# A software pipeline over the layer-norm tiles of an eight-core transformer layer

## The diff under test

The body of a tile is cut in three: a front (load, memset, sum, square, six small VectorE operations), the square root with the operation behind it, and a back (normalised tile, transposes, copy to the stage). The front of tile j is now recorded before the back of tile j-1, and before the projections of the group that tile j-1 completes; the square root of tile j comes behind them. Projections, stores and router are the same code, moved into a function. The number of operations and their sizes stay.

```diff
-        for g in range(A_NG):
-            st_sl = g % 2
-            for tt in range(4):
-                j = g * 4 + tt
-                ...
-            stage_rdy = [g_toks[-1]]
+        tile_info = {}
+        pending = None
+
+        def emit_tile_front(j):
+            sl = j % 3
+            c0 = sl * 8
+            ldt = sch.emit("sync", lambda e, j=j, sl=sl: e.dma_start(
+                out=xb[sl], in_=xf[j * 128:(j + 1) * 128, :]),
+                waits=xb_free[sl], inc=s_ld, inc_k=16)
+            ms_tok = sch.emit("vector", lambda e, c0=c0: e.memset(
+                stats[:, c0:c0 + 2], 0.0), inc=s_v)
+            sm_tok = sch.emit("scalar", lambda e, sl=sl, c0=c0: e.activation(
+                junk, xb[sl], AF.Identity, accum_out=stats[:, c0:c0 + 1]),
+                waits=[ldt, ms_tok], hard_waits=list(junk_free[0]), inc=s_s)
+            sq_tok = sch.emit("scalar", lambda e, sl=sl, c0=c0: e.activation(
+                junk, xb[sl], AF.Square, accum_out=stats[:, c0 + 1:c0 + 2]),
+                hard_waits=[sm_tok], inc=s_s)
+            junk_free[0] = [sq_tok]
...
+            rec_tok = sch.emit("vector", lambda e, c0=c0: e.reciprocal(
+                stats[:, c0 + 5:c0 + 6], stats[:, c0 + 4:c0 + 5]),
+                hard_waits=[t8], inc=s_v)
+            tile_info[j] = dict(sl=sl, c0=c0, rec=rec_tok)
+
+        def emit_sqrt_nm(j):
+            ti = tile_info[j]
+            c0 = ti["c0"]
+            sst_tok = sch.emit("scalar", lambda e, c0=c0: e.activation(
+                stats[:, c0 + 6:c0 + 7], stats[:, c0 + 5:c0 + 6], AF.Sqrt),
+                waits=[ti["rec"]], inc=s_s)
+            nm_tok = sch.emit("vector", lambda e, c0=c0: e.scalar_tensor_tensor(
+                stats[:, c0 + 7:c0 + 8], stats[:, c0 + 2:c0 + 3], -1.0,
+                stats[:, c0 + 6:c0 + 7], op0=ALU.mult, op1=ALU.mult),
+                waits=[sst_tok], inc=s_v)
+            ti["nm"] = nm_tok
+
+        def emit_tile_back(j):
...
+            xn_tok = sch.emit("scalar", lambda e, sl=sl, c0=c0, xsl=xsl: e.activation(
+                xn[xsl], xb[sl], AF.Identity,
+                scale=stats[:, c0 + 6:c0 + 7], bias=stats[:, c0 + 7:c0 + 8]),
+                waits=[ti["nm"]] + list(xn_free[xsl]), inc=s_s)
+            xb_free[sl] = [xn_tok]
...
+            tr_tok = sch.emit("tensor", do_tr,
+                              waits=[xn_tok, const_tok] + list(tr_free[0]),
+                              inc=s_t)
+            xn_free[xsl] = [tr_tok]
+            ev_tok = sch.emit("vector", lambda e, st_sl=st_sl, tt=tt: e.tensor_copy(
...
+                waits=[tr_tok] + list(stage_free[st_sl] if tt == 0 else ()), inc=s_v)
+            tr_free[0] = [ev_tok]
+            ti["ev"] = ev_tok
+
+        def emit_group_projs(g):
+            nonlocal fm_i, tm_i, rt_free, sp_tok_last
             st_sl = g % 2
+            stage_rdy = [tile_info[g * 4 + 3]["ev"]]
...
+        sp_tok_last = None
+        for j in range(A_NG * 4):
+            emit_tile_front(j)
+            if pending is not None:
+                emit_tile_back(pending)
+                if pending % 4 == 3:
+                    emit_group_projs(pending // 4)
+            pending = j
+            emit_sqrt_nm(j)
+        emit_tile_back(pending)
+        emit_group_projs(A_NG - 1)
```

More of the change, by code:

```diff
@@ L458, in build_nc @@
         stgfm_i = 0
-        junk_free = ()
+        junk_free = [()]
+        tr_free = [()]
         INV_D = 1.0 / D
-        for g in range(A_NG):
-            st_sl = g % 2
-            g_toks = []
-            for tt in range(4):
-                j = g * 4 + tt
[L467 to L535, removed]
-            stage_rdy = [g_toks[-1]]
@@ new lines, in build_nc @@
+        tile_info = {}
[15 more added lines that the diff above has]
+            junk_free[0] = [sq_tok]
+            sch.emit("vector", lambda e, c0=c0: e.tensor_scalar_mul(
+                stats[:, c0 + 2:c0 + 3], stats[:, c0:c0 + 1], INV_D),
+                waits=[sq_tok])
+            t5 = sch.emit("vector", lambda e, c0=c0: e.tensor_scalar_mul(
+                stats[:, c0 + 3:c0 + 4], stats[:, c0 + 1:c0 + 2], INV_D), inc=s_v)
+            t6 = sch.emit("vector", lambda e, c0=c0: e.tensor_mul(
+                stats[:, c0 + 4:c0 + 5], stats[:, c0 + 2:c0 + 3], stats[:, c0 + 2:c0 + 3]),
+                hard_waits=[t5], inc=s_v)
+            t7 = sch.emit("vector", lambda e, c0=c0: e.tensor_sub(
+                stats[:, c0 + 4:c0 + 5], stats[:, c0 + 3:c0 + 4], stats[:, c0 + 4:c0 + 5]),
+                hard_waits=[t6], inc=s_v)
+            t8 = sch.emit("vector", lambda e, c0=c0: e.tensor_scalar(
+                stats[:, c0 + 4:c0 + 5], stats[:, c0 + 4:c0 + 5], EPS, None, op0=ALU.add),
+                hard_waits=[t7], inc=s_v)
+            rec_tok = sch.emit("vector", lambda e, c0=c0: e.reciprocal(
+                stats[:, c0 + 5:c0 + 6], stats[:, c0 + 4:c0 + 5]),
+                hard_waits=[t8], inc=s_v)
+            tile_info[j] = dict(sl=sl, c0=c0, rec=rec_tok)
@@ new lines, in emit_tile_back, with do_tr @@
+        def emit_tile_back(j):
+            ti = tile_info[j]
+            sl, c0 = ti["sl"], ti["c0"]
+            tt = j % 4
+            st_sl = (j // 4) % 2
+            xsl = j % 2
+            xn_tok = sch.emit("scalar", lambda e, sl=sl, c0=c0, xsl=xsl: e.activation(
[3 more added lines that the diff above has]
+            xb_free[sl] = [xn_tok]
+            def do_tr(e, xsl=xsl):
+                r = None
+                for dc in range(8):
+                    r = e.transpose(tr_ps[:, dc * 128:(dc + 1) * 128],
+                                    xn[xsl][:, dc * 128:(dc + 1) * 128], idb_sb)
+                return r
+            tr_tok = sch.emit("tensor", do_tr,
[3 more added lines that the diff above has]
+            ev_tok = sch.emit("vector", lambda e, st_sl=st_sl, tt=tt: e.tensor_copy(
+                xnT_stage[st_sl].rearrange("p (dc t) -> p dc t", dc=8)[:, :, tt * 128:(tt + 1) * 128],
+                tr_ps.rearrange("p (dc t) -> p dc t", dc=8)),
+                waits=[tr_tok] + list(stage_free[st_sl] if tt == 0 else ()), inc=s_v)
+            tr_free[0] = [ev_tok]
+            ti["ev"] = ev_tok
@@ L592, in build_nc @@
                 stgtm_free[sti] = [stok]
-            sp_tok = None
             if g < OWN_G:
@@ L648, in build_nc @@
                         hard_waits=[r13], inc=s_v)
-            stage_free[st_sl] = [sch.tok(s_t)] + ([sp_tok] if sp_tok else [])
+            stage_free[st_sl] = [sch.tok(s_t)] + ([sp_tok] if g < OWN_G else [])
+        sp_tok_last = None
[9 more added lines that the diff above has]
+        emit_group_projs(A_NG - 1)
         wf_tok = sch.tok(s_v)
@@ L655, in build_nc @@
                 a2_ps[0:8, 0:128], wfull_sb[:, j * 8:(j + 1) * 8], idf_sb),
-                waits=[wf_tok] + list(tr_free), inc=s_t)
+                waits=[wf_tok] + list(tr_free[0]), inc=s_t)
             ev = sch.emit("vector", lambda e, j=j: e.tensor_copy(
@@ L659, in build_nc @@
                 waits=[t_tok], inc=s_v)
-            tr_free = [ev]
+            tr_free[0] = [ev]
         qh1_sb = qh2_sb = None
```

## The program it belongs to

```python
def reference(qz, U, V, Wr, rb, W1, W2, W3, Ws1, Ws2, Ws3):
    x = qz                                   # (2, 8192, 1024) f32
    xn = layernorm(x)                        # (x - mean) / sqrt(var + 1e-5)
    # attention-like term: 16 heads of 64
    zu = (xn @ U.T * 0.03125), zv = (xn @ V.T * 0.03125)
    qh = sigmoid(einsum('bcsr,bctr->bcst', zu, zv))
    g1 = einsum('bcst,bctr->bcsr', qh, zv)
    g2 = einsum('bcst,bcsr->bctr', qh, zu)
    attn = (g1 @ U + g2 @ V) * 0.03125
    # 8 experts, the best 2 weighted by a softmax, and one shared expert
    logits = xn @ Wr * 0.03125
    w_full = top2_softmax(logits, logits + rb)
    h = (xn @ W1[e]) * silu(xn @ W3[e])      # H = 2048
    ffn = sum_e w_full[e] * (h @ W2[e]) + (xn @ Ws1 * silu(xn @ Ws3)) @ Ws2
    return x + attn + ffn
```

## Baseline

| | before |
|---|---|
| time | 11745.06 us, median of 2 runs (11569.29 to 11920.82) |
| profiled execution's own time | 11569.29 us |
| its span, slowest of 8 cores | 11567.5 us (the cores: 11284.0 to 11567.5 us) |
| TensorE matmul busy | 9601.0 us (83%), mean granted clock 0.821 |
| ScalarE busy | 4734.9 us (41%) |
| VectorE busy | 1297.2 us (11%) |
| chain that ended last | PE 53%, ACT 29%, another core or an unknown queue 9%, DVE 3%, issue 3%, DMA 2% |

### Its profile

One profiled execution on the slowest core, in us unless ns is written; L12 is line 12 of the kernel. 1 busy time (PEld: TensorE's weight loads), 2 busy tenths in 40 slices (PEclk: granted clock), 3 DMA queues, 4 the chain that ended last, 5 costly groups with the idle time before them and its releaser, 6 DMA issues.

```text
span 11567.5 us, 93419 instructions; the slowest of 8 cores (11284.0 to 11567.5 us)
## 1 busy us (share of the span) xinstructions
PE 9601.0 (83%) x35632; PEld 3003.4 (26%) x35632; DVE 1297.2 (11%) x2145; ACT 4734.9 (41%) x4795; POOL 24.4 (0%) x50
## 2 busy tenths in 40 slices
PE   2000656669999999999999999999999999999997
PEld 1000222221111222121122221122444444444433
DVE  1000332220000000000000000000222222222121
ACT  0000111114776999597589995696000010010000
POOL 0000000000000000000000000000000000000000
PEclk6555777775776999597599995699999999999987
DMA  9999122221000000000000000000233323333223
GB/s 118 111 113 113 59 66 66 66 66 28 17 15 10 17 17 17 9 20 14 9 17 17 17 17 15 10 17 15 88 95 91 99 88 99 102 87 95 86 86 109
DMA packets 726797, 635.32 MB, mean 55 GB/s; under 512 B 279256, under 2 KB 611160, under 8 KB 720736
## 3 DMA queue, kind: packets, MB, share of 16 engines
q1 hardware_dynamic: 718976, 507.69, 15.8%
q0 software_dynamic: 7392, 121.65, 9.6%
HBM read 671.24 MB, written 197.13 MB: 75 GB/s over the span
## 4 chain that ended last, share of the span: by engine, by line
PE 53%; ACT 29%; another core or an unknown queue 9%; DVE 3%; issue 3%; DMA 2%; ACTq 0%; SPq 0%; DVEq 0%
ACT arena_b L740 27%; PE ps L213 9%; PE ps L714 9%; PE ps L219 9%; PE ps L733 9%; PE ps L258 8%; PE ps L547 4%; PE ps L574 4%; DMA arena_f<-xf 1%; DVE arena_f L276 1%; ACT arena_b L506 1%; ACT arena_f L474 1%; ACT arena_f L477 1%; PE ps L523 1%
## 5 line engine op out<-in xcount | busy, mean ns | idle before, releaser
L740 ACT ACTIVATE arena_b<-ps 128x1024 bf16<-128x1024 f32 x4096 | 4181.7, 1024 | 1164.2 <-PE ps L733 996.2
L714 PE MATMUL ps<-arena_b 128*64 128x512 bf16 x8192 | 2975.2, 451 | 8.9 <-ACT arena_b L740 6.8
L733 PE MATMUL ps<-arena_b 64*128 64x512 bf16 x8192 | 2891.7, 439 | 38.9 <-ACT arena_b L740 26.7
L228 ACT ACTIVATE arena_b<-ps 128x1024 bf16<-128x1024 f32 x288 | 294.9, 1024 | 2927.4 <-PE ps L219 2927.3
L523 PE MATMUL ps<-idb_sb,arena_b 128*128 128x128 bf16 x512 | 64.7, 306 | 1592.5 <-ACT arena_b L506 1566.1
L714 PEld LDWEIGHTS ps<-arena_b 128*64 128x64 bf16 x8192 | 609.9, 115 | 2155.3 <-issue 2150.1
L213 PE MATMUL ps<-arena_b 128*128 128x512 bf16 x4608 | 1104.7, 395 | 45.3 <-DMA arena_b<-w3b 18.7
L258 PE MATMUL ps<-arena_b 128*128 128x512 bf16 x4608 | 1049.0, 392 | 50.2 <-DVE arena_b L231 47.7
L219 PE MATMUL ps<-arena_b 128*128 128x512 bf16 x4608 | 1073.4, 387 | 0.0
L733 PEld LDWEIGHTS ps<-arena_b 64*128 64x128 bf16 x8192 | 471.2, 97 | 2124.6 <-issue 2118.2
L474 ACT ACTIVATE arena_f<-arena_f 128x1024 f32<-128x1024 f32 x64 | 67.6, 1056 | 1868.9 <-DMA arena_f<-xf 1764.8
(11 more groups left out here) (71 smaller groups left out, 1253.2 us busy)
## 6 DMA issues: line engine op xcount, KB each, us to landing
arena_b<-w2b SPq DMA_DIRECT2D x128, 1024.0 KB
arena_b<-w1b SPq DMA_DIRECT2D x128, 512.0 KB
arena_b<-w3b SPq DMA_DIRECT2D x128, 512.0 KB
arena_f<-xf SPq DMA_DIRECT2D x80, 512.0 KB
w1b<-w POOLq DMA_DIRECT2D x8, 4096.0 KB, 449.7
w2b<-w POOLq DMA_DIRECT2D x8, 4096.0 KB, 488.4
w3b<-w POOLq DMA_DIRECT2D x8, 4096.0 KB, 526.9
zu_fm<-arena_b SPq DMA_DIRECT2D x16, 1024.0 KB, 4.4
```

Source lines behind the costliest of these rows:

```text
L228: si_tok = sch.emit("scalar", lambda e, pp=pp, wsl=wsl: e.activation(sl_sb[wsl], ps3[pp], AF.Silu), waits=[mm_tok] + sl_free[wsl], inc=s_s)
L714: r = e.matmul(qh_ps[p0:p0 + 64, sgg * 512:(sgg + 1) * 512], tmbuf[sl][:, t * 64:(t + 1) * 64], A_sb2[tp2][b][:, sg * 512:(sg + 1) * 512], ...
L733: r = e.matmul(psc[b][:, sg * 512:(sg + 1) * 512], fmbuf[r0:r0 + 64, t * 128:(t + 1) * 128], ownbuf[r0:r0 + 64, sgg * 512:(sgg + 1) * 512] ...
L740: sig_tok[(t, b)] = sch.emit("scalar", lambda e, b=b, tp2=tp2: e.activation(A_sb2[tp2][b], psc[b], AF.Sigmoid), waits=[sc_tok] + list(last ...
```

## On the chip

The kernel now needs 1.5% less time.

The changed kernel takes 11470.63 us (median of 14 runs, 11348.09 to 12058.22), the kernel before 11604.62 us (median of 13 runs, 11489.41 to 12208.85). The ratio of the times is 0.9854, with a 95% interval from 0.9792 to 0.9916: faster, by 0.8% to 2.1%. Whether the gain is under or over 2% is not settled by it.

The account below looks back on a forecast made before the run. TensorE's idle gap of about 38 us between phase A's groups was to shrink to 31; fifteen groups at 7.5 us save 113 us of 11,569 us, the rest untouched. Predicted 11,460 us, range 11,320 to 11,650 us.

Parts of the forecast that it names:

- The gap would be 31 instead of 38 us: Phase A, between groups' projections: load 6.6, three tiles of 6.1, next tile's statistics 2.5, last scaling, transpose and eviction 3.5.
- The load to the first sum: Phase A, gap between groups: a load claimed to take 6.6 us of the 31 us.
- a tile: Phase A, gap: sum and square 2.5, scaling 1.25, transpose and wait 1.2, eviction, small product and memset 1.1; together 6.1 us.
- the last stretch to the matmuls: Phase A, gap's end: statistics of the next group's first tile 2.5 us, last scaling, transpose and eviction 3.5 us.
- 7.5 us a group, 113 us in fifteen: Phase A: each group saves 7.5 us of TensorE's gap; fifteen groups save 113 us, 1.0% of 11,569 us.
- The stretch up to 1145 us: Phase A's start: set by the casts of the weights, which hold the transfers for 1016 us; claimed to stay.
- The way to a slower kernel: Group 0: fifth tile's load held some 290 us by casts; 11,750 us if stores lag; slower by over 2%: 0.05.

## Looking back

### Why the prediction was right, and which terms were off

The forecast was 11,460 us with a range of 11,320 to 11,650, by a sum of 113 us (1.0%) saved in phase A. Measured were 11470.63 us and a ratio of 0.9854 (0.9792 to 0.9916). That the time was met within 11 us is in part luck: the sum started from one run of 11,569 us, 35 below the median of 11604.62, and took off 21 us less than the 134 by which the medians differ, and these two errors cancel in part.

**The main cause.** The time went out of the gap between two groups of projections, in which TensorE has only transposes to do. The change takes the first tile's load and statistics out of it and lets the other tiles overlap. The gap fell from 38.4 us (core 1 before) to 30.1 (core 5 after), the period of a plain group from 96.7 and 97.8 by turns to 88.8, and the 14 periods from group 1 to group 15 from 1411 to 1282 us (medians): 129 us. The strips start 132 us earlier, and the medians of the whole kernel differ by 11604.62 - 11470.63 = 134 us. The experts' matmuls take as long as before (3092.5 and 3091.9 us on core 5).

**The gap would be 31 instead of 38 us: right, by terms that were close.** The forecast added up one load, three tiles, the statistics of the next group's first tile and a last scaling, transpose and eviction, and this is the chain that the trace shows, with 30.1 us. The load to the first sum took 7.2 us (6.6 forecast), a tile 5.65 to 5.77 (6.1), the last stretch to the matmuls 5.7 (2.5 + 3.5). Within a tile the way is also the one forecast: sum and square, scaling, transpose, eviction, and then the small memset behind the eviction, for which ScalarE stood idle 1.6 us before the next sum (at 1731.64).

**7.5 us a group, 113 us in fifteen: too small.** The run shows 129 us in fourteen periods, 9.2 each by the medians. Where the groups before took 96.7 and 97.8 us by turns, it is 8.5 for plain and 8.4 for router groups. The rest is that the gap of the kernel before was read from one boundary, where the first sum started 6.55 us after the store; on other cores it was up to 8.2 us, and the period up to 99. The fifteenth boundary, from the first group to the second, lies in the casts and gave nothing.

**What the overlap and what the move over the boundary are worth.** The prediction added them up as one sum and did not ask whether they overlap. With the tiles of a group overlapped and nothing moved over the boundary, 14 periods were 100 us shorter; with load and statistics of the first tile moved and no overlap, 101 to 117 (median 114); with both, 129. Each alone gives most of the whole, and in plain groups the move alone reached the same 88.8 us, to which TensorE's clock contributes (last section). The reason is a place in ScalarE's order: the change puts sum and square of the next group's first tile ahead of the last scaling of this group. There are then again four sums in the gap. With only that one order turned, the last scaling first, a group took 85.4 us and the 14 periods were 171 us shorter than before. The load alone, issued before the projections, gave 82 us: it removes 6.8 us from each plain group and nothing from router groups.

**The stretch up to 1145 us, in which the casts of the weights hold the transfers, stays: right.** On core 5 the first sum behind it started at 1152.53 us in the changed kernel and at 1154.87 in the kernel before.

**The way to a slower kernel, the fifth tile's load caught by the casts for 290 us, 11,750 us: the load was caught, for 48 us, and it cost nothing in the end, as the forecast thought.** The load took 47.8 us instead of 8, and group 0's projections started 42 us later (94.4 against 52.8). 290 us is what a store of 1 MB took in the middle of the casts (69.14 to 357.65 on core 5 before). The load is half as large and was issued at 40.70, when the first casts had just been issued (from 37.98 on); which of the two made it shorter is not tested. Its delay went on through group 0's stores (on core 5 the last was issued at 993 us instead of 954), but that store landed when the casts were over, at 1151 and 1154 us in the two kernels, and the next load with it. The Trainium skill, page "DMA: Bandwidth & Descriptors", section "Queues, rings and completion order", says that each DMA engine goes round between the queues that have work, a packet at a time. The trace agrees in kind: a 512 KB load beside the casts took 47.8 us, much more than 8, and yet it landed some 1,060 us before the casts ended.

**What is open.** The ratio's centre, 1.46% or 169 us, lies above the 129 to 134 us that the traces show; 134 us are 1.2% and inside the interval. The rest can be chance: core spans move in steps of about 108 us (last section), and in the one profiled execution of each both kernels had 5129 to 5345 us in the strips. How much the strips can hide is seen where only the overlap was put in: the kernel took 11321.95 us, 302 less than the one before beside it, with a phase A only 100 us shorter.

### What to carry to other kernels

In a program with in-order engines, count what stands between a group's last store and its next matmul on the real path, before and after, place by place: two remedies for the same wait do not add up, and a prefetched item that is queued ahead of the current group's last step takes its place on the path. Record the last step of the current group first, then the next group's prefetch, then the long work that is to cover it; here this made phase A another 42 us shorter, though the whole kernel was not shown to gain by it. A load that waits only behind stores in its own queue is the cheapest thing to move, and here it gave 82 of the 129 us by itself.

### What the runs showed that was not expected

**The clock decides how much of a gap comes back.** At the start of a group's projections TensorE runs at the low level (0.50, 1.2 GHz) for a while, and how long varies. Two boundaries of the kernel before, core 1, follow each other: behind a gap of 38.43 us the projections start at 1705.72 and the period is 96.67 us, behind one of 38.38 they start at 1802.34 and it is 97.78. In the changed kernel, core 0 has a gap of 30.66 us (projections from 1657.03) and core 7 one of 29.45 (from 1653.37), and both have a period of 88.7. The first and the next 3 us of each (window, its length, busy us of PE, PEld, DVE, ACT and POOL, granted clock, DMA share, GB/s), before:

```profile
1705.72:1708.72 3.00, 3.00 (x8) 1.07 (x9) 0.00 (x0) 0.00 (x0) 0.00 (x0) 0.52 0.00 0
1708.72:1711.72 3.00, 3.00 (x16) 1.34 (x15) 1.38 (x2) 0.00 (x0) 0.00 (x0) 1.00 0.00 0
1802.34:1805.34 3.00, 3.00 (x8) 1.05 (x9) 0.00 (x0) 0.00 (x0) 0.00 (x0) 0.50 0.03 5
1805.34:1808.34 3.00, 3.00 (x10) 1.12 (x9) 0.69 (x1) 0.00 (x0) 0.00 (x0) 0.62 0.00 0
```

and after, core 0 and then core 7:

```profile
1660.03:1663.03 3.00, 3.00 (x16) 1.35 (x15) 1.38 (x2) 0.00 (x0) 0.00 (x0) 1.00 0.00 0
1656.37:1659.37 3.00, 3.00 (x11) 1.16 (x10) 0.69 (x1) 0.00 (x0) 0.00 (x0) 0.67 0.00 0
```

The matmuls come at the slow rate for 2.9 us in one case and for 5.0 to 5.4 us in the other, which makes up to 1.2 us of the period. That is where the periods "by turns" come from, and it is why kernels whose gaps differ by a microsecond can show the same period. So the 88.8 us that the change and the move alone share do not say that their gaps are equal.

**The strips' time goes in steps.** In six kernels with the same strip code, most cores took one of 4804, 4912, 5021, 5129, 5237 or 5345 us, 108 us apart. The windows show where a step comes from, here inside a fast head and inside the slow one behind it; the kernel before, core 1 (columns as above):

```profile
2914.00:3044.00 130.00, 129.17 (x474) 29.73 (x472) 0.00 (x0) 120.11 (x118) 0.00 (x0) 0.99 0.10 19
3060.00:3290.00 230.00, 230.00 (x473) 36.07 (x472) 0.00 (x0) 120.88 (x119) 0.00 (x0) 0.50 0.05 8
```

A strip has 16 heads, and there are two strips. One head runs as a whole either at the low level or at the high one (2.4 GHz): from its first sigmoid to the next head's it takes 249 to 250 us or 140 us; in the traces of the six kernels, 48 cores, each of the first 31 heads took one or the other. At the low level TensorE is busy throughout and ScalarE half of the time; at the high one 128 sigmoids of 1.02 us fill 131 of the 140 us. The steps are the number of slow heads: 3 of 32 give 4804 us, 8 give 5345. It was 6 to 8 before and 6 to 8 after. The clock changes only at a head's end. There, TensorE had small pauses (busy 1.17 of 2 us), and the clock fell; at the next head's end, with a pause too (busy 5.17 of 6 us), it rose from 0.50:

```profile
3058.00:3060.00 2.00, 1.17 (x5) 0.33 (x6) 1.27 (x1) 2.00 (x3) 0.00 (x0) 1.00 1.11 270
3060.00:3062.00 2.00, 2.00 (x7) 0.35 (x6) 0.00 (x0) 1.40 (x2) 0.00 (x0) 0.57 1.24 254
...
3306.00:3312.00 6.00, 5.17 (x21) 1.22 (x20) 0.00 (x0) 5.37 (x6) 0.00 (x0) 1.00 0.80 175
```

On this core a pause of 0.6 to 0.8 us stands at the end of every head, also where the clock stays as it is, so the pause alone does not decide.

The Trainium skill, page "TensorE: Matmul & The Clock Gate", section "What's actually happening", says that activity releases the throttle. In a slow head it did not: TensorE was busy for 230 of 230 us and stayed at 0.50; the measurement decides. What settles the state of a head is open. It is hardly chance alone: the kernel with the overlap alone stayed below every run of the kernel before in all four of its runs, and its fastest core took 10,896 to 10,991 us in each of them, where no core of the changed kernel came under 11,129 in 14 runs. In the profiled execution it had 3 to 6 slow heads a core, though it changes nothing in the strips. The changed kernel with the last scaling first had 5 to 11. The line of the sigmoids on its core 1, to be held against those of core 5 above:

```profile
L760 ACT ACTIVATE arena_b<-ps x4096: 1017/1024/1025, 2540.4 to 7452.4; 128x1024 bf16<-128x1024 f32 x196
```

It starts its strips within 6 us of the changed kernel's core 5 and ends them 438 us earlier, four steps of 108. Such a step is nearly as large as the whole gain of the change.
